# Moving the fourth tile's score products from VectorE to GpSimd, behind the key differences

**Profiler page.** The page is one execution under the profiler, slowest core; times in us unless marked ns, Lnnn a source line. Parts: engine busy times, 40 slices in busy tenths (PEclk is TensorE's granted clock), DMA queues, the critical chain, the costliest instruction groups (busy, mean ns, idle before and its releaser), DMA issues.

```text
span 2988.8 us, 56010 instructions
## 1 busy us (share of the span) xinstructions
PE 2679.7 (90%) x11580; PEld 2043.8 (68%) x11580; DVE 2785.0 (93%) x2564; ACT 2652.5 (89%) x14922; POOL 1901.2 (64%) x813
## 2 busy tenths in 40 slices
PE   8976899989989899989899899899889898989888
PEld 7854666766767666666667677667667676666667
DVE  6769999999999999999999999999999999999962
ACT  3326999999999999999999999999999999999982
POOL 1014766676667667667766766666666676677654
PEclk9977999999999999999999999999999999999999
DMA  6651334343434434334334343443434344342327
GB/s 224 197 174 56 108 104 130 99 131 94 132 101 120 120 106 126 100 120 115 118 102 138 95 123 113 109 126 99 131 93 135 98 122 118 106 134 64 95 93 267
DMA packets 127745, 361.47 MB, mean 121 GB/s; under 512 B 19441, under 2 KB 23809, under 8 KB 127489
## 3 DMA queue, kind: packets, MB, share of 16 engines
q1 hardware_dynamic: 122368, 341.93, 39.9%
q10 hardware_dynamic: 5120, 17.30, 1.5%
HBM read 216.02 MB, written 143.13 MB: 120 GB/s over the span
## 4 chain that ended last, share of the span: by engine, by line
DVE 43%; PE 18%; issue 18%; ACT 12%; POOL 1%; DVEq 1%; DMA 1%; ACTq 0%; SPq 0%; POOLq 0%
DVE prod L1217 11%; DVE prod L1153 11%; PE ps L931 6%; DVE prod_act L1153 4%; DVE prod L1227 4%; DVE score L1175 4%; ACT z L1068 4%; PE ps L944 4%; PE ps L909 4%; DVE prod L1235 3%; ACT z_sq L1061 3%; ACT prod_act L1041 3%; DVE hidden L1250 3%; PE ps L1016 1%; PE ps L898 1%
## 5 line engine op out<-in xcount | busy, mean ns | idle before, releaser
L797 POOL TENSOR_TENSOR r_rms<-ms,neg_half 128x16 f32<-128x16 f32 x192 | 629.6, 3279 | 363.9 <-ACT z_sq L1061 363.9
L1068 ACT ACTIVATE z<-z,r_rms 128x64 f32<-128x64 f32 x3072 | 753.1, 338 | 5.4 <-POOL r_rms L797 5.4
L1061 ACT ACTIVATE z_sq<-z 128x65 bf16<-128x65 f32 x3072 | 741.1, 255 | 0.0
L909 PE MATMUL ps<-w_scan,both_t 128*128 128x256 f32 x3072 | 699.3, 381 | 0.7 <-ACT both_t L1033 0.7
L1217 DVE TENSOR_TENSOR prod<-ps,s_exp 128x3072 f32<-128x3072 f32 x192 | 644.1, 3355 | 22.5 <-DVE s_exp L1202 7.1
L909 PEld LDWEIGHTS ps<-w_scan,both_t 128*128 128x128 f32 x3072 | 587.3, 191 | 82.1 <-ACT both_t L1033 1.1
L931 PE MATMUL ps<-exp_xt,up_t 128*128 128x512 f32 x1152 | 577.8, 648 | 60.1 <-DVE hidden L1250 34.4
L1061 ACT ACTIVATION_READ_ACCUMULATOR z_sq<-z 128x1 f32 x3072 | 608.3, 198 | 0.0
L1041 ACT ACTIVATE prod_act<-prod_act 128x64 f32<-128x64 f32 x2304 | 553.2, 246 | 37.9 <-DVE prod_act L1153 37.9
L806 POOL TENSOR_TENSOR both<-left,X 128x1024 f32<-128x1024 f32 x192 | 453.5, 2362 | 137.8 <-DVE prod L1153 124.2
L815 POOL TENSOR_TENSOR rel<-X 128x768 f32 (+1 forms) x192 | 348.7, 1816 | 294.0 <-DVE s_exp L1202 222.3
(11 more groups left out here) (121 smaller groups left out, 2963.7 us busy)
## 6 DMA issues: line engine op xcount, KB each, us to landing
state<-X SPq DMA_DIRECT2D x384, 256.0 KB, 3.3
left<-state SPq DMA_DIRECT2D x384, 256.0 KB, 3.8
gates<-gate_dram SPq DMA_DIRECT2D x256, 256.0 KB, 4.5
xnt_dram<-xn_t ACTq DMA_DIRECT2D x16, 512.0 KB, 4.9
state<-ident_rows SPq DMA_DIRECT2D x16, 512.0 KB, 4.9
exp_xt<-xnt_dram SPq DMA_DIRECT2D x16, 512.0 KB, 4.6
v_dram<-hidden SPq DMA_DIRECT2D x16, 512.0 KB, 4.5
exp_x<-in_L_attn_x_dram SPq DMA_DIRECT2D x16, 512.0 KB, 5.2
```

The costliest lines, as they stand in the source:

```text
L797: pool.tensor_tensor(r_rms[u % 2][:, :], ms[u % 2][:, :], neg_half[:, :], ALU.pow).then_inc(rms_ready, 1)
L909: mm = pe.matmul(ps[V_BANKS[t // 2]][:, (t % 2) * C:(t % 2 + 1) * C], both_t[u % 3][:, k, t * P:(t + 1) * P], w_scan[:, k, :], start=(k == ...
L1061: ins = nc.scalar.activation(z_sq[:, j, :], z[u % 2][:, j, :], ACT.Square, scale=(1 + j % LANES) * HD ** -0.5, accum_out=ms[u % 2][:, j:j ...
L1068: ins = nc.scalar.activation(z[u % 2][:, j, 0:HD], z[u % 2][:, j, 0:HD], ACT.Copy, scale=r_rms[u % 2][:, j:j + 1])
```

**Starting point.**

| quantity | value |
|---|---|
| median of 3 runs | 2996.54 us (2992.0 to 2999.53) |
| the profiled execution's own time | 2990.62 us |
| its span in the profile | 2988.8 us |
| granted TensorE clock, mean | 0.969 |
| VectorE busy | 2785.0 us (93%) |
| TensorE busy | 2679.7 us (90%) |
| ScalarE busy | 2652.5 us (89%) |
| GpSimd busy | 1901.2 us (64%) |
| GpSimd, mean of one: inverse root, sum left + right, new state | 3.28, 2.36, 2.18 us |

**Task.**

```python
q = left.reshape(B, T, LANES, hd)          # LANES 4, hd 64
k = right.reshape(B, T, LANES, hd)
v = ((left + right) @ W).reshape(B, T, LANES, hd)
scores = jnp.einsum('btld,btmd->btlm', q, k) * hd ** (-0.5)
att = jax.nn.softmax(scores, axis=-1)
z = jnp.einsum('btlm,btmd->btld', att, v)
z = _rms_norm(z) / denom                   # denom 1, 2, 3, 4 by lane
return left + z.reshape(B, T, C)
```

**Modification.** GpSimd forms the products of the fourth tile right behind the key differences, five rounds ahead of the state instead of VectorE four ahead. GpSimd computes its chunk addresses at the start of the round, before its waits. The two marker waits ahead of the differences are gone; the differences now wait for both kinds of products to be done with the old ones. ScalarE waits once at the start for the score memory to be cleared.

```diff
--- before.py
+++ after.py
@@ -796,28 +796,43 @@
                     pool.wait_ge(sq_done, UNROLL * i + u + 1)
                     pool.tensor_tensor(r_rms[u % 2][:, :], ms[u % 2][:, :], neg_half[:, :], ALU.pow).then_inc(rms_ready, 1)
 
-                def add_sides(i, u):
+                def place(i, u):
+                    return pool.snap(place_of(UNROLL * i + u) * G)
+
+                def add_sides(i, u, at):
 
                     n = UNROLL * i + u
-                    at = pool.snap(place_of(n) * G)
                     pool.wait_ge(left_loaded[u % LEFTS], 16 * BATCH * ((UNROLL // LEFTS) * i + u // LEFTS + 1))
                     pool.wait_ge(both_turned, 2 * n + 2)
                     stand(pool, "pool")
                     pool.tensor_tensor(both[:, :, :], left[u % LEFTS][:, :, :], x_chunk(at), ALU.add).then_inc(both_ready, 1)
 
-                def relate(i, u):
+                def relate(i, u, at):
 
                     n = UNROLL * i + u
-                    at = pool.snap(place_of(n) * G)
                     x = by_lane(x_chunk(at))
                     wait_past(pool, prod_ready, n)
+                    wait_past(pool, prod_act_ready, n)
                     stand(pool, "pool")
                     pool.tensor_tensor(rel[:, :, :, :], x[:, :, 1:LANES, :], x[:, :, 0:1, :].broadcast_to([P, G, MD, HD]),
                                        ALU.subtract).then_inc(rel_ready, 1)
 
-                def new_state(i, u):
+                def products_for_act(i, u):
+
                     n = UNROLL * i + u
-                    at = pool.snap(place_of(n) * G)
+                    first = G - ACT_TILES
+                    pool.wait_ge(rel_ready, n + 1)
+                    pool.wait_ge(left_loaded[u % LEFTS], 16 * BATCH * ((UNROLL // LEFTS) * i + u // LEFTS + 1))
+                    wait_past(pool, score_act, n)
+                    stand(pool, "pool")
+                    q = left[u % LEFTS][:, first:G, :].rearrange("p t (l d) -> p (t l) d", l=LANES).unsqueeze(2)
+                    k = rel[:, first:G, :, :].rearrange("p t m d -> p (t m) d").unsqueeze(1)
+                    pool.tensor_tensor(prod_act[:, :, :].rearrange("p (l m) d -> p l m d", l=LANES),
+                                       q.broadcast_to([P, LANES, MD, HD]), k.broadcast_to([P, LANES, MD, HD]),
+                                       ALU.mult).then_inc(prod_act_ready, 1)
+
+                def new_state(i, u, at):
+                    n = UNROLL * i + u
                     pool.wait_ge(z_scaled, n + 1)
                     stand(pool, "pool")
                     pool.tensor_tensor(by_lane(x_chunk(at)), by_lane(left[u % LEFTS][:, :, :]),
@@ -825,17 +840,19 @@
 
                 def a_round(i, u, last):
                     if not last or u + 4 < UNROLL:
+                        sides_at = place(i, u + 4)
+                    if not last or u + 5 < UNROLL:
+                        rel_at = place(i, u + 5)
+                    state_at = place(i, u)
+                    if not last or u + 4 < UNROLL:
                         pool.wait_ge(prod_ready, UNROLL * i + u + 5)
-                        add_sides(i, u + 4)
-                    if u % 2 and (not last or u + 2 < UNROLL):
-                        pool.wait_ge(share_ready, softmax_of(i, u + 2) + 1)
-                    if not u % 2 and (not last or u + 4 < UNROLL):
-                        pool.wait_ge(score_raw, UNROLL * i + u + 5)
+                        add_sides(i, u + 4, sides_at)
                     if not last or u + 5 < UNROLL:
-                        relate(i, u + 5)
+                        relate(i, u + 5, rel_at)
+                        products_for_act(i, u + 5)
                     if last and u == UNROLL - 1:
                         values_by_state(0, 1)
-                    new_state(i, u)
+                    new_state(i, u, state_at)
                     if last and u == UNROLL - 2:
                         values_by_state(0, 0)
                     if not last or u + 1 < UNROLL:
@@ -858,15 +875,19 @@
                 for j in range(2):
                     ins = pool.memset(z[j][:, :, HD:HD + 1], (RMS_EPS * HD) ** 0.5)
                 ins.then_inc(eps_set, 1)
-                relate(0, 0)
-                add_sides(0, 0)
+                relate(0, 0, place(0, 0))
+                products_for_act(0, 0)
+                add_sides(0, 0, place(0, 0))
                 for u in range(1, 3):
-                    add_sides(0, u)
-                    relate(0, u)
+                    add_sides(0, u, place(0, u))
+                    relate(0, u, place(0, u))
+                    products_for_act(0, u)
                 inverse_rms(0, 0)
-                relate(0, 3)
-                add_sides(0, 3)
-                relate(0, 4)
+                relate(0, 3, place(0, 3))
+                products_for_act(0, 3)
+                add_sides(0, 3, place(0, 3))
+                relate(0, 4, place(0, 4))
+                products_for_act(0, 4)
                 rounds(pool, a_round)
                 out_chunks(pool, 2, lambda i, u, last: values_by_state(i, u))
 
@@ -1116,6 +1137,7 @@
                         square(i, u + 1)
 
                 act.wait_ge(eps_set, 1)
+                act.wait_ge(w_split, 2)
                 for u in range(3):
                     copy_turned(0, u, 0)
                     copy_turned(0, u, 1)
@@ -1154,15 +1176,10 @@
                                                    q.broadcast_to([P, count, LANES, MD, HD]),
                                                    k.broadcast_to([P, count, LANES, MD, HD]), ALU.mult)
 
-                def products_for_act(i, u):
+                def products_for_dve(i, u, start=False):
                     n = UNROLL * i + u
                     dve.wait_ge(rel_ready, n + 1)
                     dve.wait_ge(left_loaded[u % LEFTS], 16 * BATCH * ((UNROLL // LEFTS) * i + u // LEFTS + 1))
-                    wait_past(dve, score_act, n)
-                    products(prod_act, G - ACT_TILES, ACT_TILES, u).then_inc(prod_act_ready, 1)
-
-                def products_for_dve(i, u, start=False):
-                    n = UNROLL * i + u
                     if start and u > 1:
                         dve.wait_ge(score_raw, n)
                     else:
@@ -1272,7 +1289,6 @@
                     if mixes:
                         add_lanes(i, u + 1)
                     if scores:
-                        products_for_act(i, u + 4)
                         products_for_dve(i, u + 4)
                         sum_scores(i, u + 4)
                     if shares:
@@ -1295,7 +1311,6 @@
                 nc.vector.memset(score[:, :, :, :], 0.0).then_inc(w_split, 1)
                 dve.wait_ge(w_split, 2)
                 for u in range(LANES):
-                    products_for_act(0, u)
                     products_for_dve(0, u, True)
                     sum_scores(0, u)
                     if u % 2 == 0:
```

**Estimate beforehand.** The prediction took ScalarE to become the bound once VectorE lost the products: about 70% of at most 92 us of ScalarE idle time, 65 us, off 2996.5 gives 2932 us, with a range of 2900 to 2985 us.

**Effect.** Change in run time: +2.0%.

The changed kernel takes 3056.61 us (3050.18 to 3057.65, 4 runs) beside 2996.98 us for the kernel before: a ratio of 1.0197, 95% interval 1.0184 to 1.0209. It is slower by about 60 us. The profiled execution has a span of 3055.8 us.

The account below looks back on a forecast made before the run.

Parts of the forecast that it names:

- VectorE is the fullest engine and ScalarE close behind: In the scan's rounds, before the change: VectorE busy 165.08 us of a 168 us stretch, ScalarE 162.15.
- The move leaves VectorE near 153 us of the stretch: On VectorE: 192 products of 966 ns leave, 185.4 us in all, 11.7 us of the 168 us stretch.
- GpSimd has room: On GpSimd: the products add 1.9 us a round, about 23 us of the stretch, making 140 of 168.
- The new state and the inverse root are hardly late: On GpSimd: it can make the products while ScalarE scales, so the state and root behind them should hardly be late.
- ScalarE becomes the bound and 65 us are won: In the rounds: ScalarE's idle 3.5% is 92 us at most; about 70% of it, 65 us, is won.
- The strongest way to the other side: GpSimd's round fills, the root starts late, ScalarE waits about 0.4 us; 0.2 us a round lost, about 3035 us; slower 0.13.

**Why the prediction was wrong.**

The prediction said 2932 us; the kernel took 3056.61, 60 us more than before.

The main cause is that VectorE and GpSimd stop each other where a VectorE instruction has two inputs in SBUF (the on-chip memory) and a GpSimd instruction reads SBUF, and the change puts more such pairs side by side. Four variants of the changed kernel show it. Three VectorE instructions are varied, the pair sum (the second addition of the mix), the shift (the softmax's subtraction of the maximum) and the shares (its division), and GpSimd's inverse root; GpSimd's sum, differences, products and state are the same in all four:

| changed kernel, with | time, us | ratio to before |
|---|---|---|
| nothing taken away | 3056.61 | 1.0197 |
| VectorE's pair sum, shift and shares given one input | 3064.95 | 1.0246 |
| GpSimd's inverse root replaced by writes of about its unstopped length | 3008.86 | 1.0049 |
| both | 2954.60 | 0.9869 |

By the ratios, taking these stops away on both sides is worth 3.3% of the time before, about 98 us; on the root's side alone 1.5%, about 44; on VectorE's side alone nothing (0.5% slower). The kernel before has a part of them too: with writes of only 2.0 us in place of the root, both edits together took 33 us off it and 103 off the changed kernel. So some 70 us of stops came with the change, and they outweigh what it won. The Trainium skill, "SBUF — State Buffer", section "Who interferes with whom", has the rule, and the trace agrees: a pair sum that meets no GpSimd instruction takes 0.95 us, one that begins during GpSimd's new state ends 0.81 us behind it. The two sides are not independent. With VectorE's three instructions freed, its products lay on the beginning of the root in 52 of 116 rounds (21 of 118 in the changed kernel); then ScalarE waits for the root (72.5 us, 9.7 in the changed kernel) and TensorE for the sum behind it.

- VectorE is the fullest engine and ScalarE close behind: held. VectorE was busy 165.08 of 168 us, ScalarE 162.15.
- The move leaves VectorE near 153 us of the stretch: this is the step that failed. It took the removed 966 ns a round, 185 us in all, for time won. VectorE was busy 160.95 us with fewer rounds in the stretch, and over the whole span its busy time rose from 2785.0 to 2792.1 us. The removed records overlapped their neighbours, so about 154 us went; and 154 us came back, because VectorE's pair sum went from 1193 to 1597 ns, its shift from 322 to 733 and its shares from 302 to 681. With the stops away VectorE did come near the forecast (1546.90 of 1680 us, 154.7 of 168). The kernel before already had a sign of them: the pair sum, the sum of lanes and the fourth tile's products have the same 768 elements, but took 1193, 958 and 966 ns.
- GpSimd has room: its busy time was forecast well (140 forecast, 137.97 measured) and it did not overflow: in 99 of 118 rounds it still waited for ScalarE's squares. But busy time was the wrong measure: VectorE's pair sums, shifts and shares that began while GpSimd's sum, differences, products or state ran stood still until those ended.
- The new state and the inverse root are hardly late: this failed too, for the root's end. The root started on time, 0.18 us behind ScalarE's squares (0.08 before), but ended 3.62 us behind them instead of 3.34, at worst 5.41 instead of 3.81. The sum for TensorE ended at worst 8.75 us behind them instead of 7.10.
- ScalarE becomes the bound and 65 us are won: with the stops away on both sides ScalarE is the fullest engine (busy 1641.68 of 1680 us) and the time is 2954.60, inside the forecast range. But that is no measure of the move. With writes of 2.0 us in place of the root on both, the kernel before took 2958.98 us without stops and the changed kernel 2947.06: the move itself was worth about 12 us. The 65 us were mis-sized: once its stops are gone, ScalarE is the fullest engine of the kernel before as well (1640.44 of 1680 us, VectorE 1636.33), so that unloading VectorE can win little.
- The strongest way to the other side was named with a GpSimd round that fills up, a late root, a wait of ScalarE and both engines slower beside each other, 0.2 us a round, 3035 us; slower at all had a chance of 0.13. Only the last of these came: GpSimd's round did not fill up, the root began 0.18 us behind the squares, and ScalarE waited 9.7 us for it in 192 rounds, not 0.4 us in each. A round got 0.32 us longer (13.83 to 14.15).

A rival was that GpSimd's round in fixed order is too long. Putting back the two waits ahead of the differences makes exactly that: 3165.95 us, with GpSimd waiting only 15.0 us for ScalarE and VectorE 99.4 us for GpSimd's state. The changed kernel waits 163.9 us on the first count and shows no wait of the second kind among its larger ones. And with both kinds of stops away GpSimd is busy nearly as long (1325.60 against 1375.67 of 1680 us), at 2954.60 us. Leaving out the two waits alone, with the products on VectorE, gave 2984.89 us (0.9973), so that part of the change was a small gain. Nor does TensorE's mean granted clock go with the time: 0.96 in the changed kernel, 0.955 in the run with the root alone replaced, 48 us faster.

Open stays how much of the 33 us between the kernel before and the same kernel without stops comes from the stops and how much from the root's stand-in, which was 0.9 us shorter there; on the changed kernel the shorter stand-in was worth 5 to 8 us. GpSimd's earlier address computation was not tested by itself. The stand-ins leave out the root and parts of the softmax and of the mix; that their data change no time was not tested.

**What to carry to other kernels.**

Before moving work from VectorE to GpSimd, list VectorE's instructions with two SBUF inputs and GpSimd's that read SBUF, and look which will lie beside which; a busy share does not show it. Where an instruction's mean is above that of another one of the same size, look at its single cases: here the pair sum's shortest case (0.95 us) was its price, and the rest was a collision. Relieving the fuller engine may only move its long instructions onto the other's short one that everything waits for.

**What the runs showed of the hardware.**

- A stopped instruction ends about its own length, less some 0.14 us, behind the one that stopped it: the pair sum takes 0.95 us alone and ends 0.81 us behind, the shift 0.28 and 0.15, the shares 0.26 and 0.11, GpSimd's inverse root 2.91 and 2.76.
- VectorE is not stopped for the whole of the inverse root: products that began while the root was running took 2.56 us in the kernel before (185 of 185 rounds between 300 and 2900 us), no longer than those that began beside nothing in the one after (2.56), and 30 shifts that began during a root took 0.30 us, against 0.28 alone. The root works on 16 elements a partition for 2.9 us. The Trainium skill, "SBUF — State Buffer", section "Summary: rules for kernel authors", has the second of two such instructions blocked until the first finishes; for the root this measurement decides.
- The busy time that an instruction's removal frees can be less than its record: the 192 removed products of 0.966 us overlapped their neighbours on VectorE by 0.16 us each.
- Small memsets on GpSimd overlap: one of 64 elements shows 150 ns, but twelve in a row took 1.1 us and eighteen of 16 elements 0.91 us.
- Stops can make rounds alternate: with VectorE's three instructions given one input, the ends of successive roots lay about 16.1 and 12.0 us apart in turn, for up to ten rounds on end, while VectorE's products began 14.7 and 13.5 us apart.
